# Square roots of the attention part as exp(ln(x)/2), with ScalarE's table sets loaded by hand

### What does this kernel compute?

```python
def _layernorm(x, axis=-1, eps=1e-05):
    m = jnp.mean(x, axis=axis, keepdims=True)
    v = jnp.var(x, axis=axis, keepdims=True)
    return (x - m) / jnp.sqrt(v + eps)

def _l2norm(v):                       # of each head of q, k and v
    return v / (jnp.linalg.norm(v, axis=-1, keepdims=True) + EPS)

# attention, H = 16 heads of D = 32
q = (x @ wq.T).reshape(B, T, H, D).transpose(0, 2, 1, 3)   # k and v alike
q, k, v = (_l2norm(q), _l2norm(k), _l2norm(v))
scores = jnp.einsum('bhqd,bhkd->bhqk', q, k) * tau[0]
p = jax.nn.softmax(jnp.where(causal, scores, -jnp.inf), axis=-1)
out = jnp.einsum('bhqk,bhkd->bhqd', p, v) * nu[0]

# FFN: softmax router over 64 experts, top 4, gated experts and 2 shared ones
topk_scores, topk_idx = jax.lax.top_k(jax.nn.softmax(flat @ Wr + router_bias), 4)
h = jax.nn.silu(xb @ Wg) * (xb @ Wu)
hs = jax.nn.silu(flat @ Sg) * (flat @ Su)

x = x + _layernorm(attention(_layernorm(x)))
x = x + _layernorm(ffn(_layernorm(x)))
```

### What was edited?

In the attention part each square root on ScalarE becomes two activations, a natural logarithm and an exponential of half of it, the second waiting on a semaphore that the first raises. One table set that holds both functions is loaded once, at the start of ScalarE's list. A load written by hand drops all automatic ones, so the FFN part gets its loads by hand too: ahead of and behind the root and the router's exponential, each ahead of the wait. The last root of the attention part, which is taken inside the FFN part, has a load on either side.

```diff
+LN_EXP_SET, SILU_SET, ROOT_SET = "natural_log_exp_and_others", "silu_and_others", "sqrt_and_others"
...
         def scalar(act):
+            act.preload_act_table_set(LN_EXP_SET)
             act.sem_inc(exp_ready, 2)
+
+            def sqrt(out, x, by_ln, done, n):
+
+                act.activation(out, x, ACT.Ln).then_inc(by_ln, 1)
+                act.wait_ge(by_ln, n)
+                act.activation(out, out, ACT.Exp, scale=0.5).then_inc(done, 1)
 
             def ln_sqrt(n, b):
                 act.wait_ge(ln_ve[n], b + 1)
-                act.activation(root[:, n, :], ve[:, n, :], ACT.Sqrt).then_inc(ln_root[n], 1)
+                sqrt(root[:, n, :], ve[:, n, :], act_ln[n], ln_root[n], b + 1)
...
                         heads = slice(0, QK if t == TB - 1 else QK + HEADS)
-                        act.activation(nrm[:, heads], ss[:, heads], ACT.Sqrt).then_inc(nrm_ready, 1)
+                        sqrt(nrm[:, heads], ss[:, heads], act_qkv, nrm_ready, b * TB + t + 1)
...
                         act.wait_ge(ssv_ready, b + 1)
-                        act.activation(nrm[:, QK:], ss[:, QK:], ACT.Sqrt).then_inc(nrmv_ready, 1)
+                        sqrt(nrm[:, QK:], ss[:, QK:], act_v, nrmv_ready, b + 1)
...
             act.wait_ge(first_ve, 1)
-            act.activation(root[:, 0, 0:SOON], ve[:, 0, 0:SOON], ACT.Sqrt).then_inc(first_root, 1)
+            sqrt(root[:, 0, 0:SOON], ve[:, 0, 0:SOON], act_first, first_root, 1)
...
             def ln_sqrt(n):
+                if n <= 2 * LAST:
+                    act.preload_act_table_set(ROOT_SET)
                 act.wait_ge(ln_ve, n + 1)
                 act.activation(root[:], ve[:], ACT.Sqrt).then_inc(ln_root, 1)
+                if n < 2 * LAST:
+                    act.preload_act_table_set(SILU_SET)
...
             def top_exps(g):
+                act.preload_act_table_set(LN_EXP_SET)
                 act.wait_ge(top_ready, g + 1)
                 act.activation(top_exp[:], top_exp[:], ACT.Exp).then_inc(top_exp_ready, 1)
+                act.preload_act_table_set(SILU_SET)
...
+            act.preload_act_table_set(SILU_SET)
             for t in range(GT):
                 hi_part(0, t)
...
                 if k == TICKS:
+                    act.preload_act_table_set(LN_EXP_SET)
                     tail["root"]()
+                    act.preload_act_table_set(SILU_SET)
```

More of the change, by code:

```diff
@@ L248, in attention_programs @@
         x_first, x_in = sem("x_first"), sem("x_in")
-        first_ve, first_root, dve_first = sem("first_ve"), sem("first_root"), sem("dve_first")
+        first_ve, first_root, dve_first, act_first = (
+            sem(n) for n in ("first_ve", "first_root", "dve_first", "act_first"))
         norm_out, x_copied, h2_stored = sem("norm_out"), sem("x_copied"), sem("h2_stored")
@@ L266, in attention_programs @@
         norm_ready, tau_ready = sem("norm_ready"), sem("tau_ready")
+        act_qkv, act_v, act_ln = sem("act_qkv"), sem("act_v"), two("act_ln")
         dve_setup, dve_x, dve_qkv, dve_head, dve_att = (
```

### What does the profiler show before the change?

How to read it: one execution, slowest core, us unless ns; L and a number is a source line. 1 busy time by engine, 2 the same in 40 slices (tenths; PEclk the granted TensorE clock), 3 DMA queues, 4 the chain that set the end, 5 groups by cost and what they waited for, 6 DMA issues and landing times.

```text
span 1720.3 us, 25923 instructions
## 1 busy us (share of the span) xinstructions
PE 1597.7 (93%) x9504; PEld 1083.7 (63%) x9504; DVE 872.2 (51%) x2054; ACT 809.4 (47%) x986; POOL 534.4 (31%) x573
## 2 busy tenths in 40 slices
PE   7979999899897999978987899999999999999987
PEld 6743367433574336733345677778888888888865
DVE  7856359553596635954556755662212212212356
ACT  3567745677356774576753323332222222222353
POOL 1013410234002340033325345554444444433100
PEclk9989999899998999989998999999999999999998
DMA  9300001300003000121026426344988897885697
GB/s 365 103 22 1 1 1 37 63 1 2 2 25 74 1 1 1 52 47 50 26 80 171 173 99 239 129 151 134 255 225 211 228 243 201 228 247 133 186 230 185
DMA packets 89080, 198.76 MB, mean 116 GB/s; under 512 B 13071, under 2 KB 13199, under 8 KB 87040
## 3 DMA queue, kind: packets, MB, share of 16 engines
q1 hardware_dynamic: 61440, 135.52, 23.1%
q0 software_dynamic: 27520, 61.61, 17.7%
HBM read 130.25 MB, written 77.79 MB: 121 GB/s over the span
## 4 chain that ended last, share of the span: by engine, by line
PE 73%; DVE 12%; ACT 6%; issue 5%; DMA 3%; POOL 1%; ACTq 0%; DVEq 0%; SPq 0%; POOLq 0%
PE ps_att L483 14%; PE ps_att L458 7%; PE ps_ffn L69 7%; PE ps_ffn L71 7%; PE ps_ffn L70 7%; PE ps_ffn L1428 7%; PE ps_att L69 4%; PE ps_att L71 4%; PE ps_att L70 4%; PE ps_ffn L1439 3%; PE ps_att L498 2%; ACT probs L553 2%; PE ps_att L419 2%; PE ps_ffn L1418 2%; DVE stats_f L1591 1%
## 5 line engine op out<-in xcount | busy, mean ns | idle before, releaser
L553 ACT ACTIVATE probs<-ps_att,tau_sb 128x1024 f32<-128x1024 f32 x288 | 330.8, 1200 | 116.8 <-PE ps_att L458 116.5
L357 POOL TENSOR_TENSOR probs<-probs,tri 128x256 f32<-128x256 f32 x256 | 188.9, 758 | 388.9 <-ACT probs L553 388.8
L483 PE MATMUL ps_att<-probs,v_now 128*33 128x512 f32 (+3 forms) x1536 | 286.8, 501 | 9.1 <-POOL probs L357 8.6
L879 DVE COPY sums<-ps_att 33x512 f32<-33x512 f32 x128 | 87.9, 687 | 208.7 <-PE ps_att L483 206.7
L69 PE MATMUL ps_ffn<-hT_now,weights 128*128 128x512 f32 x384 | 173.5, 452 | 15.8 <-DVE prod_sh L1626 10.2
L483 PEld LDWEIGHTS ps_att<-probs,v_now 128*33 128x33 f32 x1536 | 75.6, 112 | 168.6 <-issue 105.3
L458 PE MATMUL ps_att<-qT,kT 64*128 64x512 f16 (+3 forms) x1536 | 157.9, 334 | 21.8 <-ACT probs L553 15.1
L1256 POOL DMA_INDIRECT tok<-pair,cell x128 | 134.2, 1048 | 128.1 <-DVE cell L1683 91.5
L69 PE MATMUL ps_att<-weights,hT_hi 128*128 128x512 f32 x384 | 161.3, 420 | 6.6 <-DVE hT_lo L761 2.9
L1300 POOL DMA_INDIRECT acc<-y,tok_tab x64 | 101.9, 1592 | 208.4 <-DMA acc<-y,tok_tab 155.4
L458 PEld LDWEIGHTS ps_att<-qT,kT 64*128 64x128 f16 x1536 | 61.3, 96 | 146.8 <-issue 62.0
(11 more groups left out here) (199 smaller groups left out, 2774.1 us busy)
## 6 DMA issues: line engine op xcount, KB each, us to landing
w_gu<-in_L_ffn_Wg SPq DMA_DIRECT2D x64, 256.0 KB, 3.1
w_gu<-in_L_ffn_Wu SPq DMA_DIRECT2D x64, 256.0 KB, 3.5
w_d<-in_L_ffn_Wd SPq DMA_DIRECT2D x64, 256.0 KB, 4.6
hT<-hT_route SPq DMA_DIRECT2D x7, 2048.0 KB
hT_now<-hT POOLq DMA_DIRECT2D x7, 2048.0 KB, 10.8
out<-att POOLq DMA_DIRECT2D x16, 512.0 KB, 5.7
h<-h_sh SPq DMA_DIRECT2D x8, 1024.0 KB, 5.2
acc<-acc SPq DMA_DIRECT2D x8, 1024.0 KB, 9.4
```

The costliest lines, as they stand in the source:

```text
L357: last = pool.tensor_tensor(block_at, block_at, tri[:].unsqueeze(1).broadcast_to([P, 2, P]), ALU.mult)
L483: last = pe.matmul(ps[s * ODD:s * ODD + VW, BANK_SUM + f, col:col + n * P], v_now[:, slot, s, kb, :], probs_of(c, s)[:, at:at + n * P], st ...
L553: act.activation(probs[:, place_of(c), :], ps[:, at:at + 2, :].rearrange("p a b -> p (a b)"), ACT.Exp, bias=tau_sb[:, 2:3], scale=tau_sb[: ...
L879: dve.tensor_copy(sums[rows, f * BANK:(f + 1) * BANK], ps[rows, BANK_SUM + f, :]).then_inc(sums_done, 1)
```

### What were the times without the change?

| | |
|---|---|
| time, median of 3 | 1720.82 us (1720.76 to 1727.07) |
| profiled execution | 1722.03 us, span 1720.3 us |
| TensorE (PE) busy | 1597.7 us, 93% |
| VectorE (DVE) busy | 872.2 us, 51% |
| ScalarE (ACT) busy | 809.4 us, 47% |
| GpSimd (POOL) busy | 534.4 us, 31% |
| chain that ended last, by engine | PE 73%, DVE 12%, ACT 6%, issue 5%, DMA 3% |
| mean granted TensorE clock | 0.97 |

### Faster or slower?

Faster: a run takes 1.2% less time than it did.

The changed kernel took 1703.96 us, median of 4 runs (1703.26 to 1705.02), against 1723.41 us (1720.76 to 1727.07, 4 runs) for the kernel before, measured with it: a ratio of 0.9883, 95% interval 0.9866 to 0.9900. It is 19.5 us faster, where 5 us were forecast.

What follows compares the result with a forecast made beforehand. TensorE was taken to bound both parts of a batch, ScalarE only at short places. 1720.8 us less 8.5 for removed loads plus 3 for added activations gave 1715.3, with slips 1716 us; range 1710 to 1724 us.

Steps and rivals of the forecast that it cites:

- within 0.5%: Whole kernel: the case that its time stays within 0.5% of the kernel before; chance 0.66.
- the FFN part's loads count zero: FFN part: 48 loads for 38, on a mostly idle engine and ahead of its waits, cost or gain zero.
- the FFN part's ten extra loads land on the chain: FFN part: ten extra loads cost 12.8 us; part of the strongest way to 1734 us; slower had chance 0.12.
- the load pair around the root in the middle of each score stage: Score stages: TensorE's 1.9 us wait for delayed exponentials goes, gaining about 1.8 us in each of 4 batches, 7 us.
- The load ahead of the first exponential of the first batch: First batch: a load on the chain just ahead of its first exponential goes, gaining 1.3 us more.
- The added activations: QKV stage ends, 4 batches by 0.55 us, 2.2 us, plus 0.8 us for three layer norm roots: together 3 us lost.
- VectorE, nearly full in these stages: QKV stages: VectorE passes 0.27 us on in each of 32 tiles, 8.6 us; slower had chance 0.12.

### Why was the prediction wrong?

The forecast was 1716 us, within 1710 to 1724, with "within 0.5%" as the likeliest case. The kernel took 1703.96 us against 1723.41, 1.2% faster. The direction was right, the size was not.

**The main cause of the outcome is that table loads of 1.28 us on ScalarE no longer stand where TensorE has to wait for what follows them.** It has two halves. In the attention part the pair of loads around the layer norm root in the middle of each score stage is gone, and the four score stages are 10.6 us shorter. In the FFN part the Silu loads moved into a rest of ScalarE, and the router groups and the last group are 11.2 us shorter. With the attention part alone changed the kernel took 1712.8 us, 10.2 us less than before; with the FFN part's loads alone changed it took 1712.7 us, 10.3 us less. Both together gave 19.5 us.

**The step that failed: that the FFN part's loads count zero.** The prediction argued that the loads ahead of Silu and the root were "ahead of their waits already", and so were hidden. The first was true and the second didn't follow. A load is hidden only where the engine rests between the end of the load and the work that needs it. The automatic load stood just ahead of the Silu that needed it, but behind a cast (of prod_sh to aT_hi) that had itself waited 8.10 us for VectorE. The Silu began 0.01 us behind the load, so its input was there. So the load ran in the middle of a chain of VectorE, ScalarE, VectorE and TensorE, while the 8.10 us of rest ahead of the cast went unused. Moved by hand right behind the root, it lies in that rest. The sign was in the trace of the kernel before: the Silu loads' idle time ahead of them was 0.3 us for 17 loads, which says only that each began the moment the previous instruction ended. What had to be read was the next instruction, which for 11 of these 17 loads started 0.01 us behind their end. The experiment is direct: with only the Silu loads behind the layer norm roots moved back to just ahead of the next Silu, which also takes four loads away (10 in place of 14), the kernel took 1712.6 us, 8.6 us more, and TensorE's wait for hT_route in the router groups went from 4.6 back to 7.3 us (7.2 before).

The prediction also named a danger, that the FFN part's ten extra loads land on the chain at 12.8 us. They cost little: the router groups and the last group are shorter with them, and the stretch with the experts alone took 469.1 and 469.2 us with two loads and with four. Behind the last shared Silu 1.9 us were given back, where the Silu load behind a root now stands ahead of the normalisation of a tile; with the Silu loads moved back 1.3 of them returned.

**The score stages: right in mechanism, too small in size.** The prediction put the load pair around the root in the middle of each score stage at 1.8 us a stage, about 7 us in all, which is the wait for the exponentials that the trace lists there. TensorE's waits for the exponentials fell from 15.1 to 6.3 us, 8.8 us, and the four stages became 10.6 us shorter. The stretch around the root alone became 2.4 and 2.5 us shorter in two stages and 3.8 us in the other two, 12.5 us in all. Part of the loss stands in the trace as busy time of the same matmuls and not as a wait, and in two of the four stages before the granted clock had fallen there as well. With two loads put back around that root and all else as changed, the waits were 15.2 us again and the profiled span 11.1 us longer. With one load the stretch was 1.1 to 1.3 us longer in each stage, and the kernel took 1709.2 us, 5.2 us more than the changed one. The load ahead of the first exponential of the first batch is gone as foreseen: that QKV stage is 0.8 us shorter although its norms take longer, where 1.3 us were forecast. The two terms, 7 and 1.3 us, make 8.3 us and not the 8.5 us that the sum used.

**The added activations: right.** 3 us were forecast for 46 second activations on the chain at the ends of the QKV stages and at the layer norm roots. TensorE's wait for qT rose by 2.1 us (9.9 to 12.0), and the start became 1.2 us longer. Of the latter not all is the change's, as four other kernels with the same start took 0.2 to 0.9 us more than before there. With the norms and the QKV stages' roots in one activation again and two well-placed loads a batch, the kernel took 1701.0 us, 2.9 us less, though set against the kernel before that ran beside each it is 1.7 us. That VectorE, nearly full in these stages, would pass 0.27 us on in each of 32 tiles (8.6 us) did not come true; its waits for the norms rose from 3.0 to 5.3 us in all, and the four QKV stages together took 338.0 us with the second activations and 335.9 us without them.

**The clock, which the prediction left out.** The same 9504 matmuls kept TensorE busy for 1591.4 us instead of 1597.7, at a mean granted clock of 0.975 instead of 0.970. What a fall costs shows at the root in the score stages, in the kernel before and in the changed one with two loads put back. In the four stages where the granted clock stayed at 1.00, the stretch around the root took 2.4 to 2.7 us more than without loads; in the four where it was 0.91 or 0.92, part of the stretch ran at 1.2 GHz in place of 2.4 and it took 3.8 to 4.0 us more. TensorE had waited for the exponentials for 1.8 to 2.8 us in all eight, and the clock fell within about 1 us of the end of these waits. With one load it waited for 0.6 to 1.3 us, and with none not at all, and in these eight stages the clock stayed at 1.00. So a fall there added some 1.3 us to the wait's own cost, and why it came in some stages with two loads and not in others stays open. In one router group the wait for hT_route shrank and the granted clock of the stretch rose from 0.94 to 1.00, with 24.5 us busy where it had been 26.1; with the Silu load moved back it was 0.94 and 26.1 again. A lower clock need not lengthen these groups: with the QKV stages' roots in one activation they took 265.9 us at a mean granted clock of 0.97, and in the changed kernel 266.1 us at 0.98. How much of the 19.5 us came by the clock was not separated. By the busy times it is up to 6.3 us.

**The table sets.** The Trainium skill, "ScalarE: Activation LUTs", section "Table sets: the hidden batching unit", says that a logarithm followed by an exponential needs one load, since one set has both. The trace agrees: of the 17 loads ahead of the attention part's functions two are left, one at the start and one ahead of the last root, which is taken inside the FFN part. The section "What ACT_TABLE_LOAD costs" of the same page gives about 1283 ns for the load and a drain of about 1380 ns besides, some 2.66 us for every switch. The load's length agrees. The drain doesn't show here: ahead of and behind the loads around the score stage's root lie 0.01 to 0.02 us, and the whole switch there and back, root included, took 2.8 us. So 1.28 us a load is the figure that holds in this kernel.

**What stays open.** With the two loads put back in the score stages, the runs scattered from 1714.68 to 1724.96 us with a median of 1722.0, 18.1 us above the changed kernel, where its waits for the exponentials account for 8.9 us and its profiled span for 11.1. The slower of these runs had the lower granted clock, 0.965 or 0.966 from 1721 us on and 0.969 to 0.973 below 1720 us. Where in the kernel it fell, and why in six runs of ten, is not shown, as only one of the ten was profiled, at 1714.76 us.

### What carries over to other kernels?

Look at each table load together with its neighbours: a load whose next instruction starts 0.01 us behind it has delayed that instruction, and is paid for where other engines wait for the result, even if it stands ahead of that instruction's wait, and the rest that could hide it often lies one or two instructions earlier. Loading the next set right behind the last use of the present one shortened the FFN part's router and last groups from 326.1 to 314.9 us, at the price of ten loads more, and gave 1.9 us back where such a load came to stand ahead of work on the path. A function replaced by two of one set pays where the switch stands in a dense stage: here 0.25 us of extra activation in place of 2.6 us of loads. In the QKV stages, where ScalarE rests, the single square root with hidden loads was as good or better, by 1.7 to 2.9 us. And read what a load costs from the length of the stretch around it: the listed waits of TensorE showed 0.7 us of the 1.1 us that one load cost.

### What did the runs show of the hardware?

One load of 1.28 us in the middle of a score stage, where ScalarE had 0.2 to 0.5 us of rest, lengthened the stretch around it by 1.1 to 1.3 us at a granted clock of 1.00. Two loads with a root between them lengthened it by 2.4 to 2.7 us where the clock stayed at 1.00, and by 3.8 to 4.0 us in the four of eight cases where it was 0.91 or 0.92. A load of the set that is already in place took 1283 ns like any other, in 12 loads of two kernels.
